# Scan kernel with gated experts on one core: B split into three bf16 numbers and spread by bf16 matmuls, and the product of dt and xc moved to GpSimd

## The edit

B of a chunk goes to DRAM beside C (one DMA, now 32 rows) and comes back folded to 128 partitions by 64. GpSimd splits it into three bf16 parts: the value rounded to bf16, the remainder rounded to bf16, and the remainder of that. DMAs lay the three parts out on 48 partitions, and the matmul that spreads B adds them up with a bf16 selector that has a one in three rows for each state. It is used for all B matmuls but the four of the first half of chunk 0, which stay float32. The products dt\*xc of chunks 1 to 3 are made by GpSimd, those of chunk 0 still by VectorE. The tile `dtp` has one buffer where it had two, `csel` lies in a buffer of `ysc`, and three more warming matmuls stand at the start of TensorE's program. Nearly all slots of the tables of jobs and steps are new.

```diff
@@ -44,44 +44,45 @@
 
 PRE_JOBS = ["tr", "xc0", "xc1", "dt", "x0", "v0", "B", "x1", "v1", "d0", "d1", "tn", "u0", "u1", "e0", "e1", "m0a"]
 EARLY = {
-    0: ["gl", "m1b", "z1", "z0"], 2: ["m1a"], 3: ["m0b"], 10: ["gs"], 11: ["gb"],
+    0: ["gl", "z0", "m1b", "z1"], 1: ["m1a"], 4: ["m0b"], 10: ["gs"], 11: ["gb"],
 }
 TABLE = [{
...
 STEPS = [{
-    "silu": [11], "log1p": [13, 17], "correct": [16, 20], "sum_dt": [15, 17], "times_dt": [23, 24],
-    "scale_rows": [1], "normalise": [7], "gate": [17, 17, 19, 20, 23, 23, 25, 25, 26, 27, 27, 27, 27, 28, 29],
-    "gate_e": [16], "gate_p": [17, 25, 25], "gate_y": [23, 38], "far": [24, 38],
+    "silu": [11], "log1p": [13, 17], "correct": [16, 20], "sum_dt": [15, 21], "times_dt": [17, 25],
+    "scale_rows": [1], "normalise": [9], "gate": [17, 18, 19, 20, 23, 23, 23, 23, 25, 26, 27, 27, 27, 28, 29],
+    "gate_e": [17], "gate_p": [17, 25, 25], "gate_y": [23, 38], "far": [23, 40], "third": [17],
 }, {
-    "silu": [11], "log1p": [14, 23], "correct": [18, 26], "sum_dt": [15, 27], "times_dt": [22, 34],
-    "scale_rows": [0], "normalise": [3], "gate": [19, 19, 22, 22, 24, 25, 25, 26, 26, 27, 27, 27, 27, 28, 29],
-    "gate_e": [20], "gate_p": [19, 25, 26], "finish": [40], "gate_y": [22, 36], "far": [23, 35],
+    "silu": [11], "log1p": [14, 21], "correct": [18, 29], "sum_dt": [15, 27], "times_dt": [20, 35],
+    "scale_rows": [0], "normalise": [6], "gate": [19, 20, 21, 22, 26, 27, 27, 27, 27, 27, 27, 28, 28, 28, 29],
+    "gate_e": [17], "gate_p": [22, 25, 26], "finish": [35], "gate_y": [22, 38], "far": [26, 40], "third": [16],
 }, {
-    "silu": [11], "log1p": [13, 17], "correct": [18, 22], "sum_dt": [18, 22], "times_dt": [22, 27],
-    "scale_rows": [0], "normalise": [7], "gate": [21, 21, 24, 25, 26, 27, 27, 27, 27, 27, 27, 27, 27, 27, 30],
-    "gate_e": [20], "gate_p": [21, 23, 25], "finish": [16], "gate_y": [22, 37], "far": [26, 28],
+    "silu": [11], "log1p": [14, 17], "correct": [18, 22], "sum_dt": [17, 23], "times_dt": [19, 27],
+    "scale_rows": [0], "normalise": [5], "gate": [21, 21, 22, 22, 26, 26, 27, 27, 27, 27, 27, 27, 28, 29, 30],
+    "gate_e": [19], "gate_p": [21, 25, 29], "finish": [15], "gate_y": [22, 38], "far": [26, 40], "third": [19],
 }, {
-    "gate_y": [23, 36], "last_table": [33],
+    "gate_y": [23, 33], "last_table": [33],
 }]
 START = {
-    "second": [1], "gate": [1, 1, 3, 3, 5, 5, 5, 5, 6, 7, 7, 8, 8, 8, 10], "gate_e": [0], "gate_p": [1, 7, 7],
+    "second": [1], "gate": [1, 2, 3, 3, 5, 6, 6, 6, 7, 8, 8, 8, 9, 9, 10], "gate_e": [0], "gate_p": [1, 7, 8],
+    "third": [9],
 }
...
@@ -89,7 +90,8 @@
 
 DVE_EXPERTS = [20, 30, 31]
 AUX = 3
-BUSY = {"row": 3, "xc1": 2}
+BUSY = {"row": 6, "xc1": 2}
+THIRDS, PIECE = 3, CH * STATES // P
 OWN = {"o"} | {f"{a}{i}" for a in "xdue" for i in range(2)} | {f"y{e}" for e in range(EXPERTS)} | {f"m{e}{b}" for e in range(EXPERTS) for b in "ab"}
 SLOTS = {n: [(j, 0) for j in EARLY[n]] for n in EARLY}
 for c in range(CHUNKS):
@@ -154,7 +156,10 @@
         sz = sb("sz", [P, 2, DB, CH])
         xc = sb("xc", [P, 2, DB, CH])
         Ct = sb("Ct", [P, 2, QUADS, CH])
-        dtp = sb("dtp", [P, 2, CH])
+        dtp = sb("dtp", [P, CH])
+        Bt = sb("Bt", [P, PIECE])
+        split = sb("split", [P, THIRDS, PIECE], BF16)
+        thirds = sb("thirds", [P, 2, CH], BF16)
         ev = sb("ev", [P, DB, CH])
         rl = sb("rl", [P, DB, CH])
         xr = rl[:, 0, :].rearrange("p (t d) -> p t d", d=D)
@@ -177,8 +182,9 @@
         negA = sb("negA", [P, BLOCKS, QUADS])
         ident = sb("ident", [P, P])
         sel = sb("sel", [P, QUADS, GROUP, GD])
+        tri = sb("tri", [P, STATES])
+        tsel = sb("tsel", [P, QUADS, GROUP, GD], BF16)
         rsel = sb("rsel", [P, GD])
-        csel = sb("csel", [P, 2, GROUP, GD])
         ones_row = sb("ones_row", [1, P])
         skip = sb("skip", [P, DB, P])
         iota8 = sb("iota8", [P, TPC, EXPERTS])
@@ -215,9 +221,10 @@
         B_first, xB = hc[:, HC_RING - 1, 0, :], hs[:, HS_RING - 1]
         hT = sb("hT", [P, 2, HB, CH])
         ysc = sb("ysc", [P, YSC_RING, CH])
-
-
-        c_rows = nc.dram_tensor("c_rows", [CHUNKS, STATES, CH], F32, kind="Internal").ap()
+        csel = ysc[:, YSC_RING - 1, 0:2 * P].rearrange("p (q i d) -> p q i d", q=2, i=GROUP)
+
+
+        bc_rows = nc.dram_tensor("bc_rows", [CHUNKS, 2 * STATES, CH], F32, kind="Internal").ap()
 
         def banks(name, n):
             return ctx.enter_context(nc.psum_tensor(name, [P, n, CH], F32))
@@ -244,6 +251,8 @@
         conv_step, silu_first = sem("conv_step"), sem("silu_first")
         last_sg_done, base_done, last_done = sem("last_sg_done"), sem("base_done"), sem("last_done")
         acc_added = sem("acc_added")
+        b_in, third_step, third_done = sem("b_in"), sem("third_step"), sem("third_done")
+        third_set, third_in = sem("third_set"), [sem(f"third_in{i}") for i in range(2)]
         c_out, c_in = sem("c_out"), [sem(f"c_in{i}") for i in range(2)]
         rep_in, rep_soft = [sem(f"rep_in{i}") for i in range(PAIRS)], sem("rep_soft")
         e_done, l_done = sem("e_done"), sem("l_done")
@@ -357,13 +366,13 @@
             def repeat_C(k):
 
                 wait_emptied(sp, "dt", k)
-                sp.dma_start(c_rows[k], dtp[RANK + STATES:RANK + 2 * STATES, k % 2, :]).then_inc(c_out, 16)
+                sp.dma_start(bc_rows[k], dtp[RANK:RANK + 2 * STATES, :]).then_inc(c_out, 16)
                 sp.wait_ge(c_out, 16 * (k + 1))
                 if k >= 2:
                     sp.wait_ge(hc_done, PER_CHUNK * (k - 1))
                 for i in range(GROUP):
                     sp.dma_start(Ct[GD * i:GD * (i + 1), k % 2],
-                                 c_rows[k].rearrange("(j s) t -> s j t", s=GROUP)[i].partition_broadcast(GD))\
+                                 bc_rows[k, STATES:].rearrange("(j s) t -> s j t", s=GROUP)[i].partition_broadcast(GD))\
                         .then_inc(c_in[k % 2], 16)
 
             def repeat_dt_u(k, pair):
@@ -378,11 +387,32 @@
                     if (k, q) != (0, 3):
                         replicas(sp, q)
 
+            def fold_B(k):
+
+                if k > 0:
+                    sp.wait_ge(third_done, k)
+                sp.dma_start(Bt[:, :], bc_rows[k, 0:STATES].rearrange("r (s t) -> (r s) t", t=PIECE)).then_inc(b_in, 16)
+
+            def unfold_thirds(k):
+
+                sp.wait_ge(third_done, k + 1)
+                if k >= 2:
+                    wait_filled(sp, "B", DB * QUADS * (k - 1) - 1)
+                for c in range(THIRDS):
+                    sp.dma_start(thirds[STATES * c:STATES * (c + 1), k % 2, :].rearrange("r (s t) -> r s t", t=PIECE),
+                                 split[:, c, :]).then_inc(third_in[k % 2], 16)
+
             for k in range(CHUNKS):
                 repeat_C(k)
+                if k > 0:
+                    fold_B(k)
+                    unfold_thirds(k)
                 for pair in range(PAIRS):
                     if (k, pair) != (0, 0):
                         repeat_dt_u(k, pair)
+                if k == 0:
+                    fold_B(k)
+                    unfold_thirds(k)
             for k in range(CHUNKS):
 
                 sp.wait_ge(*((o_done, k + 1) if k < CHUNKS - 1 else (last_done, 1)))
@@ -411,6 +441,12 @@
                     wait_replicas(eng, k - 1, pair)
             wait_emptied(eng, f"v{b}", k)
             eng.tensor_tensor(dt_u[:, b, 0, :], lg1p[:, b, :], rl[:, b, :], ALU.add).then_inc(dt_done, 1)
+
+        def times_dt(eng, k, b):
+
+            eng.wait_ge(dt_done, DB * k + b + 1)
+            wait_silu(eng, "xc", k, b)
+            eng.tensor_tensor(dt_u[:, b, 1, :], dt_u[:, b, 0, :], xc[:, k % 2, b], ALU.mult).then_inc(u_done, 1)
 
 
         @block.gpsimd
@@ -458,6 +494,29 @@
                 for b in range(DB):
                     pool.tensor_scalar(skip[:, b, :], ident[:, :], cols[:, V_DS + b:V_DS + b + 1], None, ALU.mult)\
                         .then_inc(selected, 1)
+
+            def third_selectors():
+
+                pool.tensor_tensor(tri[:, :], ident[:, 0:STATES], ident[:, STATES:2 * STATES], ALU.add).then_inc(third_set, 1)
+                pool.wait_ge(third_set, 1)
+                pool.tensor_tensor(tri[:, :], tri[:, :], ident[:, 2 * STATES:3 * STATES], ALU.add).then_inc(third_set, 1)
+                pool.wait_ge(third_set, 2)
+                for j in range(QUADS):
+                    pool.tensor_copy(tsel[:, j], tri[:, GROUP * j:GROUP * (j + 1), None].to_broadcast([P, GROUP, GD]))\
+                        .then_inc(third_set, 1)
+
+            def split_B(k):
+
+                pool.wait_ge(b_in, 16 * (k + 1))
+                if k > 0:
+                    pool.wait_ge(third_in[(k - 1) % 2], 16 * THIRDS * ((k - 1) // 2 + 1))
+                pool.tensor_copy(split[:, 0, :], Bt[:, :]).then_inc(third_step, 1)
+                pool.wait_ge(third_step, 3 * k + 1)
```

(58 more changed lines are left out.)

## What the kernel has to compute

```python
xn = layernorm(x)
# s: the scan branch
xr = xn * rsqrt(mean(xn * xn) + eps) * norm_w
xi, z = split(xr @ W_in, 2)
xc = silu(causal_conv4(xi) + conv_b)
dt, Bm, Cm = split(xc @ W_x, [64, 80])          # ranks 64, 16 and 16
dt = softplus(dt @ W_dt + b_dt)
dA = exp(dt[..., None] * -exp(A_log))
dBu = (dt * xc)[..., None] * Bm[:, :, None, :]
h[t] = dA[t] * h[t - 1] + dBu[t]                # along the 256 tokens
y = einsum("blds,bls->bld", h, Cm) + D_skip * xc
s = xn + (y * silu(z)) @ W_out
# g: softmax gate, top 2 of 8 experts, relu MLPs of width 256
g = silu(sum_e score_e * (relu(xn @ W1_e + b1_e) @ W2_e + b2_e))
out = x + s * g
```

## Baseline

| | |
|---|---|
| time, median of 3 runs | 296.18 us (295.96 to 296.21) |
| time of the profiled execution | 296.01 us |
| its span | 294.2 us |
| TensorE busy | 274.6 us (93%) |
| VectorE busy | 264.6 us (90%) |
| GpSimd busy | 235.0 us (80%) |
| ScalarE busy | 228.8 us (78%) |
| granted TensorE clock, mean | 0.993 |

### Profiler output for the unedited kernel

One profiled execution on the slowest core, in us unless ns is written; L12 is line 12 of the kernel. 1 busy time (PEld: TensorE's weight loads), 2 busy tenths in 40 slices (PEclk: granted clock), 3 DMA queues, 4 the chain that ended last, 5 costly groups with the idle time before them and its releaser, 6 DMA issues. The chain is left out here.

```text
span 294.2 us, 4278 instructions
## 1 busy us (share of the span) xinstructions
PE 274.6 (93%) x1259; PEld 144.0 (49%) x1259; DVE 264.6 (90%) x317; ACT 228.8 (78%) x444; POOL 235.0 (80%) x180
## 2 busy tenths in 40 slices
PE   7999989699999999799999999689999999999992
PEld 3543434165656445245556644225564664556461
DVE  5768999829999998999999999779999999999993
ACT  1477895989888984999988983899868677887640
POOL 6407976648799995669988999588879998799994
PEclk9999999989999999999999999999999999999999
DMA  6938671032039008432272084041039770000002
GB/s 171 276 100 194 149 172 37 0 96 53 0 81 205 4 0 188 99 102 47 53 175 60 2 194 92 1 111 38 0 84 206 176 179 0 2 0 1 3 0 71
DMA packets 16246, 25.18 MB, mean 86 GB/s; under 512 B 4136, under 2 KB 9631, under 8 KB 16224
## 3 DMA queue, kind: packets, MB, share of 16 engines
q1 hardware_dynamic: 15602, 24.25, 35.3%
q0 software_dynamic: 192, 0.52, 0.8%
q10 hardware_dynamic: 430, 0.14, 0.2%
HBM read 8.00 MB, written 1.18 MB: 31 GB/s over the span
## 5 line engine op out<-in xcount | busy, mean ns | idle before, releaser
L400 POOL TENSOR_TENSOR hc<-hs,Ct 128x1024 f32<-128x1024 f32 x63 | 149.2, 2384 | 17.3 <-DVE hs L922 12.8
L922 DVE TENSOR_TENSOR_SCAN hs<-dec,pdbu 128x1024 f32<-128x1024 f32 x64 | 144.1, 2272 | 0.6 <-ACT dec L570 0.4
L570 ACT ACTIVATE dec<-rep,negA 128x512 f32<-128x512 f32 x126 | 85.5, 722 | 0.8 <-DMA rep<-dt_u 0.8
L908 DVE TENSOR_TENSOR pdbu<-rep,px 128x1024 f32<-128x1024 f32 x62 | 73.5, 1217 | 13.6 <-PE px L1118 12.4
L1161 PEld LDWEIGHTS px<-w,hT 128*128 128x128 f32 x512 | 62.1, 194 | 16.7 <-issue 8.7
L1155 PE MATMUL px<-xnT,w 128*128 128x512 f32 x128 | 64.7, 611 | 0.7 <-DVE pdbu L908 0.5
L1161 PE MATMUL px<-w,hT 128*128 128x128 f32 x512 | 63.9, 279 | 0.5 <-DVE pdbu L908 0.5
L703 ACT ACTIVATE hT<-px,cols 128x512 f32<-128x512 f32 x64 | 43.5, 690 | 9.2 <-PE px L1155 7.6
L516 POOL TENSOR_TENSOR acc<-acc,ysc 128x512 f32<-128x512 f32 x29 | 37.8, 1303 | 9.2 <-ACT ysc L692 8.9
L692 ACT ACTIVATE ysc<-px,score 128x128 f32<-128x128 f32 x116 | 33.1, 368 | 13.9 <-PE px L1161 13.7
L1155 PEld LDWEIGHTS px<-xnT,w 128*128 128x128 f32 x128 | 21.3, 189 | 29.8 <-issue 18.2
(11 more groups left out here) (162 smaller groups left out, 276.9 us busy)
## 6 DMA issues: line engine op xcount, KB each, us to landing
rep<-dt_u SPq DMA_DIRECT2D x116, 128.0 KB, 2.4
Ct<-c_rows SPq DMA_DIRECT2D x16, 256.0 KB, 4.5
w<-in_L_ffn_W SPq DMA_DIRECT2D x1, 1024.0 KB
out<-xn SPq DMA_DIRECT2D x4, 256.0 KB, 2.5
x_sb<-in_L_attn_x SPq DMA_DIRECT2D x1, 768.0 KB, 5.8
rep<-dt_u POOLq DMA_DIRECT2D x4, 128.0 KB, 3.7
win<-in_L_attn_W_in SPq DMA_DIRECT2D x1, 256.0 KB, 3.2
x_sb<-in_L_attn_x ACTq DMA_DIRECT2D x1, 128.0 KB, 2.5
```

The costliest lines, as they stand in the source:

```text
L400: eng.tensor_tensor(hc[:, n % HC_RING], hs[:, n % HS_RING], Ct[:, k % 2, j:j + 1, :].to_broadcast([P, 2, CH]), ALU.mult).then_inc(hc_last ...
L570: act.activation(dec[:, n % DEC_RING, i, :], rep[:, q, 0, :], ACT.Exp, scale=negA[:, q, j:j + 1])\
L908: dve.tensor_tensor(pdbu[:, at:at + 2, :], rep[:, 2 * pair:2 * pair + 2, 1, :], B[:, None, :].to_broadcast([P, 2, CH]), ALU.mult).then_inc ...
L922: dve.tensor_tensor_scan(hs[:, n % HS_RING].rearrange("p b t -> p (b t)"), dec[:, n % DEC_RING].rearrange("p b t -> p (b t)"), pdbu[:, at: ...
```

## On the chip

The kernel needs nearly the same time, 0.38% less.

| | before | changed |
|---|---|---|
| time, median (lowest to highest) | 296.07 us (295.69 to 296.21) | 294.84 us (294.59 to 295.26) |
| ratio, 95% interval | | 0.9962 (0.9945 to 0.9979) |
| time of the profiled execution | 296.01 us | 294.91 us |
| its span | 294.2 us | 293.1 us |
| TensorE busy | 274.6 us | 269.9 us |

A forecast was written before the change was run, and what follows sets the result against it. The prediction took VectorE's own work and TensorE's line of jobs to set the pace in turns in the first three chunks. From 296.2 us it took 6.1 and 6 and added 4, giving 288 us, range 282.5 to 294.5.

The forecast's parts named there:

- 6 us from cheaper B matmuls, half of VectorE's wait of 12.4 us: First three chunks: cheaper bf16 B matmuls relieve TensorE, and half of VectorE's 12.4 us wait, 6 us, is won.
- 6.1 us from the products off VectorE: Chunks 1 to 3: six products dt*xc of 1.02 us each leave VectorE, winning 6.1 us.
- this work lies where VectorE is what the others wait for: The six products, 6.1 us, were placed in chunks where the others wait for VectorE.
- 4 us lost by GpSimd's added work: GpSimd becomes the limit in its fullest stretch, 61 of 65 us; with scans awaiting late C products, 4 us lost.
- The feared outcome: GpSimd stalls on dt or B's DMA, delaying scans 2 to 4 us in three chunks: about 299 us; slower 0.10.
- the sum: Whole kernel: 296.2 - 6.1 - 6 + 4 = 288 us.

## Afterwards

### Why the prediction of 288 us was wrong

The direction was right, the size was not: forecast were 8 us, measured was 1.2 us, 294.84 against 296.07 us.

**The main cause.** VectorE's idle time grew where the forecast let it shrink. In the first three chunks VectorE and TensorE take turns: VectorE waits for B, and B stands in TensorE's order behind job dt (the four matmul records that make dt, B and C from xc), which itself waits for ScalarE's silu of xc. Between the first scan and the last VectorE's work became 5.2 us less (237.85 to 232.67), but its idle time rose by 5.6 us (16.1 to 21.6), and the 64 units of the scan took 254.31 in place of 253.93 us.

Part of the new idle time comes from TensorE's clock. Behind the waits for silu the granted clock fell to the lower of its two levels (1.2 of 2.4 GHz) in three places, where in the profile before it fell in one. With that wait filled by idle matmuls of the identity, and nothing else changed, the clock stayed at 1.00, the four records of job dt took 1.88 in place of 3.70 us in the second chunk, and the 64 units took 249.94 us; the kernel took 292.95 us in place of 294.84. The same filling took 1.1 us between the scans off the kernel before, which then took 294.63 us. So in the profiles the low clock cost the change 4.4 - 1.1 = 3.3 us between the scans; by the median times, which hold the start-up and executions with another clock too, it cost 1.9 - 1.5 = 0.4 us.

The larger part of the miss is there without it. With the clock held in both kernels, VectorE's work is 5.1 us less, its idle time 2.3 us more (15.0 to 17.2), and the change is worth 2.8 us between the scans (252.78 to 249.94) and 1.7 us of time, of the 8 forecast.

The Trainium skill, page "TensorE: Matmul & The Clock Gate", section "Part 1: The HAM clock gate", says that "the default state is throttled, and activity releases the throttle". The traces agree: putting matmuls into a wait of 2.8 us turned 0.57 into 1.00 between 120 and 128 us. The length of a wait alone doesn't tell what follows: the changed kernel's clock was low behind a wait of 1.43 us in the first chunk, and with three warming matmuls less it was at 1.00 behind one of 2.85 us in the third.

**6 us from cheaper B matmuls, half of VectorE's wait of 12.4 us.** This is the step that failed. The matmul did become cheap, 0.39 us for the one bf16 record against 1.02 us for the two of a float32 one, and there are 28 of them (the forecast took the two records of each for two matmuls, and so spoke of 60). But VectorE waited 12.8 us after as 12.4 before, and 9.6 against 11.3 us where the clock was held in both. In the second chunk of the changed kernel VectorE stood still for 3.36 us up to 127.9 us, at last for one B matmul of 0.60 us; in front of that matmul TensorE had waited 2.8 us for silu and spent 5.6 us on other float32 matmuls at the low clock. In this order of jobs the wait is set by all that stands before the matmul it names. With B in bf16 alone, and the order of jobs as before, nothing was gained: 296.82 us, with 13.0 us of waiting for B.

**6.1 us from the products off VectorE.** The term was nearly right as work: VectorE's busy time fell by 5.7 us, from 264.6 to 258.9. It became time only so far as no new gap took its place: with the clock held, 2.3 us of it came back as idle time, and without that all of it. The forecast also said that this work lies where VectorE is what the others wait for, in chunks of 64 to 65 us. Those are the lengths of the stretches that were read; from scan to scan the first three chunks of the kernel before take 72.5, 62.2 and 68.8 us. Filled against filled the first became 0.3 us shorter, the second 0.5 longer and the third 3.0 shorter. And the move isn't a gain by itself: with the product on GpSimd alone, and the order of jobs as before, the kernel took 322.92 us, 27 us more, since VectorE stood 27.9 us for GpSimd's product.

**4 us lost by GpSimd's added work.** The work was foretold well: GpSimd was busy 10.1 us more (245.1 against 235.0; forecast 11.6), and 61.93 us in its fullest stretch of 65 (forecast 61). What it costs was not measured by itself. VectorE's own waits for GpSimd grew by less than 4 us: they were 4.1 us in all in the changed kernel and 1.9 us before, and 2.9 against 1.9 us with both filled. The feared outcome, GpSimd stalling in its order and holding up the others, is real in the old order, at 27 us and not 3; the new tables keep it out, with 0.7 us of waiting for the product.

**What the sum left out.** The tables of slots are no detail of the change but what makes it work. With the new ones in place, B back in float32 costs 9.7 us (304.55) and the product back on VectorE 12.4 us (307.26); with the old ones bf16 B brings nothing and the product on GpSimd loses 27 us. Each of these four kernels runs in tables that were laid out for another one, so none of the numbers is the price of the part alone. And of the three added warming matmuls the forecast said nothing: with three in place of six the changed kernel took 293.84 us, 1 us less by the medians, with intervals of the ratio that just touch (0.9907 to 0.9946 and 0.9945 to 0.9979).

**What stays open.** The length of the start-up follows the time at which TensorE's clock rises, and what sets that time isn't known. The four records that spread the taps took 3.78 us or 2.03 with six warming matmuls, and the first scan came at 28.10 or 26.06. With three, the same eight records of the convolution, begun at 10.72 and 10.75 us, took 4.99 us in the kernel before and 3.97 in the changed one, and the first scan came at 27.53 and 26.53. With the waits filled, which changes nothing of the start, the changed kernel had it at 27.98. So the 1.5 us that the changed kernel was ahead at its first scan, more than the whole gain between the two profiled executions, is luck of the execution as far as these profiles show; which start-up its other executions had isn't known. Why the clock fell in three places and not in one is also not isolated. Of the four profiles with bf16 B and no filling it fell behind all three waits for silu in two and behind two of them in two; of the four with the float32 matmul, behind one or two. Three warming matmuls more in the kernel before, and nothing else, took it from one place to two. And the mean clock of an execution doesn't give its time: executions of the kernel before took 295.5 to 296.6 us at mean clocks of 0.983 to 0.988 and 295.6 to 296.2 at 0.992 and 0.993. Three warming matmuls together with the filled waits gave 293.18 us, no less than with six, though one execution came at 290.71.

### What to carry to other kernels

When an engine with a fixed order waits for another, ask what stands between that wait and the result that the bottleneck needs; a cheaper instruction at the end of that queue may gain no more than its own few tenths of a microsecond, unless the order is laid out anew for it. Work taken off an engine can come back as gaps, as 2.3 of 5.1 us did here with the clock held, so the gaps after the change have to be forecast with it. If TensorE idles in front of a chain that others wait for, look at the granted clock behind the gap, and fill it with matmuls into a bank that is overwritten anyway: here that brought 1.5 us to one kernel and 1.9 us to the other.

### What the runs showed of the hardware

A TensorE made lighter can be a slower one: its mean granted clock went from 0.993 to 0.963 in the profiled executions (0.983 to 0.993 and 0.963 to 0.978 over all) when 28 float32 matmuls became bf16 and the order changed, and the four records of job dt went from 1.93 to 3.70 us in one chunk.

The same start-up instructions at the same time after the start ran at either level of the clock, 3.78 or 2.03 us for the same four records, and executions of one kernel differed by 2.6 us with three warming matmuls more (294.7 or 297.3 us), while those of the kernel before lay between 295.58 and 296.62.

A product of two 128x512 float32 tiles took VectorE 0.69 us in both of chunk 0's; the other six of the kernel before took 0.68 to 1.76 us, (8.1 - 1.4) / 6 = 1.1 us on average. The two longest, 1.62 and 1.76 us, ran while GpSimd was in two-tensor products of its own. The same product took GpSimd 1.28 us.

The loading of the bf16 selector of B took 92 ns where the float32 one took 190. The Trainium skill, page "TensorE: Matmul & The Clock Gate", section "Weight-path perf modes — Fast Weight Load (FWL) and DoubleRow", has a fast load of weights for 128 columns of a type other than float32, about twice as fast, and these two numbers agree.
